# Attention and mixture-of-experts block: third score bank, zeros multiplied at the start, a log-exp first guess for the norms, two gate-product buffers, second-layer sums with tokens on partitions

## The edit

- Scores go through three banks of PSUM instead of two. The attention output and its turned form now share one bank, so the values of the next batch wait for the division of the one before; their matmuls go out after group 6 instead of group 5.
- TensorE multiplies zeros 18 times before its first work, and once after each score matmul of the first batch.
- The reciprocal root of both norms starts from a guess that ScalarE makes with Ln and Exp, followed by five dependent VectorE steps; before it was a bit-trick guess and three Newton rounds, twelve steps.
- The gate product has two buffers. VectorE makes all gate products and ScalarE all squares, of the last experts too; GpSimd no longer takes part in them.
- The second layer takes the activations as the stationary operand (128 tokens) and the weights of all 256 features as the moving one: 24 matmuls of 256 columns for each expert instead of 12 of 512. The sums have tokens on partitions, so the copies and transposes at the end are gone.

```diff
-        hid_sq = sb("hid_sq", [P, T])
-        act = sb("act", [P, T])
+        act = [sb(f"act{n}", [P, T]) for n in range(2)]
...
-        att_out = ps[:, 7, :].rearrange("p (n w) -> p n w", w=VW)[:, :, 0:KVH * (HD + 1)] \
+        att_out = ps[:, 5, :].rearrange("p (n w) -> p n w", w=VW)[:, :, 0:KVH * (HD + 1)] \
             .rearrange("p n (h e) -> p h n e", h=KVH)
+        SCORE_BANK = ((0, 1, 7, 0, 1, 7, 0, 1), (7, 0, 1, 7, 0, 1, 7, 1))
+        EARLY_BANK = (4, 7, 6, 5)
...
+            def last_use(p, n):
+
+                order = SCORE_BANK[1 - p] + SCORE_BANK[p]
+                at = KV + n - 1
+                while order[at] != SCORE_BANK[p][n]:
+                    at -= 1
+                return at - KV
+
             def scores(b, p, n):
 
                 half, g = divmod(n, GROUP)
                 if g == 0:
                     pe.wait_ge(k_pad_ready, KVH * b + half + 1)
                     pe.wait_ge(t1_copied, FILLS * b + half + 1)
-                wait_reuse(pe, s_reduced, KV * b + n - 1)
-                pe.matmul(ps[:, n % 2, :], qT[p][0:QROWS, half, g, :],
+                wait_reuse(pe, s_reduced, KV * b + last_use(p, n) + 1)
+                pe.matmul(ps[:, SCORE_BANK[p][n], :], qT[p][0:QROWS, half, g, :],
                           k_pad[p][0:QROWS, half, :, :].rearrange("p k t -> p (k t)"),
                           start=True, stop=True).then_inc(s_done, 1)
...
-                    wait_reuse(pe, attT_ready, b)
+                    wait_reuse(pe, att_ready, b)
...
+                    if not back:
+                        keep_clock(1)
...
                         turn_shift(b - 1, 1)
                     if late and n == 3:
                         turn_values(b - 2)
-                    if back and n == 5:
-                        values(b - 1, 1 - p, 0)
                     if n == KV - 2:
                         if more:
                             queries(b + 1, 1 - p, 0)
                         turn_shift(b, 0)
-
+                        if back:
+                            values(b - 1, 1 - p, 0)
+
+            def keep_clock(count):
+
+                for _ in range(count):
+                    pe.matmul(ps[:, 5, :], act_hi[0][:, 0:P], act_hi[0][:, 0:HALF], start=True, stop=True)
+
+            pe.wait_ge(zeros_ready, 1)
+            keep_clock(WARM)
             pe.wait_ge(ident_r_ready, 1)
...
-                for h in range(2):
-                    toks = slice(h * HALF, (h + 1) * HALF)
-                    for c in range(C):
-                        for k, (w, a) in enumerate(((w2_hi, act_hi), (w2_hi, act_lo), (w2_lo, act_hi))):
-                            last = pe.matmul(ps[:, 2 * c + h, :], w[p][:, c, :], a[p][:, toks],
-                                             start=first and k == 0, stop=final and k == 2)
-                        if final:
-                            last.then_inc(sums_done, 1)
+                for b in range(B):
+                    for k, (w, a) in enumerate(((w2_hi, act_hi), (w2_hi, act_lo), (w2_lo, act_hi))):
+                        last = pe.matmul(ps[:, b // 2, b % 2 * E_DIM:(b % 2 + 1) * E_DIM], a[p][:, b * P:(b + 1) * P],
+                                         w[p][:, :, :].rearrange("p c d -> p (c d)"),
+                                         start=first and k == 0 and b % 2 == 0, stop=final and k == 2 and b % 2 == 1)
+                    if final and b % 2 == 1:
+                        last.then_inc(sums_done, 1)
...
-            for h in range(2):
-                turn_sums(h)
...
             def act_hi_of(i, j):
                 e = expert(i, j)
                 eng.wait_ge(act_done, e + 1)
                 wait_reuse(eng, l2_done, e - 1)
-                eng.activation(act_hi[j % 2][:, :], act[:, :], ACT.Copy).then_inc(act_hi_ready, 1)
+                eng.activation(act_hi[j % 2][:, :], act[j % 2][:, :], ACT.Copy).then_inc(act_hi_ready, 1)
...
+            def guess_of(n, norm, bs):
+
+                eng.wait_ge(moments_ready, n + 1)
+                eng.activation(ln_log[:, bs], ln_mv[norm][:, bs, 1], ACT.Ln, bias=ln_bias[:, 0:1]).then_inc(log_ready, 1)
+                eng.wait_ge(log_ready, n + 1)
+                eng.activation(ln_guess[:, bs], ln_log[:, bs], ACT.Exp, bias=ln_bias[:, 1:2], scale=-0.5).then_inc(guess_ready, 1)
+
...
+            eng.preload_act_table_set("natural_log_exp_and_others")
+            eng.wait_ge(bias_ready, 2)
+            guess_of(0, 0, slice(0, EARLY))
...
-            experts(FINAL, range(STEPS - 2), range(STEPS - 1))
-            for j, acts, made, count in ((1, act_third, last_acts, 1), (2, act[:, :], act_done, ALL - 2),
-                                         (3, act_last, last_acts, 2)):
-                eng.wait_ge(made, count)
-                eng.wait_ge(l2_done, expert(FINAL, j) - 1)
-                eng.activation(act_hi[j % 2][:, :], acts, ACT.Copy).then_inc(act_hi_ready, 1)
+            experts(FINAL, range(STEPS - 2))
+            square_of(FINAL, 2)
+            for j in range(1, STEPS):
                 w2_hi_of(FINAL, j)
-            for h in range(2):
-                eng.wait_ge(sums_done, C * h + 2)
-                eng.activation(ffnT[:, 1, h * HALF:(h + 1) * HALF], ps[:, 2 + h, :], ACT.Copy).then_inc(ffnT_ready[h], 1)
+                act_hi_of(FINAL, j)
+                if j == 1:
+                    square_of(FINAL, 3)
...
+            def rstd_step(norm, bs, step):
+
+                v, z, t = ln_var[:, bs], ln_guess[:, bs], ln_t[:, bs]
                 if step == 0:
-                    return dve.tensor_scalar(v, ln_mv[n][:, bs, 1], EPS, None, ALU.add)
+                    return dve.tensor_scalar(v, ln_mv[norm][:, bs, 1], EPS, None, ALU.add)
                 if step == 1:
-                    return dve.tensor_scalar(g, v.bitcast(I32), 1, None, ALU.logical_shift_right)
+                    return dve.tensor_tensor(t, z, z, ALU.mult)
                 if step == 2:
-                    return dve.tensor_scalar(y.bitcast(I32), g, -1.0, float(0x5F3759DF), ALU.mult, ALU.add)
-                if step % 3 == 0:
-                    return dve.tensor_tensor(t, y, y, ALU.mult)
-                if step % 3 == 1:
-                    return dve.scalar_tensor_tensor(out=t, in0=t, scalar=-0.5, in1=v, op0=ALU.mult, op1=ALU.mult)
-                return dve.scalar_tensor_tensor(out=y, in0=t, scalar=1.5, in1=y, op0=ALU.add, op1=ALU.mult)
-
-            RSTD_STEPS = 3 + 3 * NEWTON
-
-            def rstd(n, bs, ready):
+                    return dve.scalar_tensor_tensor(out=t, in0=t, scalar=RSTD_FOLD ** -2, in1=v, op0=ALU.mult, op1=ALU.mult)
+                if step == 3:
+                    return dve.scalar_tensor_tensor(out=t, in0=t, scalar=-10.0 / 3.0, in1=t, op0=ALU.add, op1=ALU.mult)
+                return dve.scalar_tensor_tensor(out=ln_rstd[norm][:, bs], in0=t, scalar=5.0, in1=z, op0=ALU.add, op1=ALU.mult)
+
+            RSTD_STEPS = 5
+
+            def rstd(norm, bs, guess, ready):
                 for step in range(RSTD_STEPS - 1):
-                    link(rstd_step(n, bs, step))
-                rstd_step(n, bs, RSTD_STEPS - 1).then_inc(ready, 1)
+                    if step == 1:
+                        dve.wait_ge(guess_ready, guess + 1)
+                    link(rstd_step(norm, bs, step))
+                rstd_step(norm, bs, RSTD_STEPS - 1).then_inc(ready, 1)
...
-            def activation(i, j, act):
+            def gated(i, j):
 
                 e, p, slot = expert(i, j), j % 2, (SHARED + j) % AHEAD
                 dve.wait_ge(squared, e - SHARED + 1)
-                dve.wait_ge(gate_bc_loaded[p], 16 * turn(i, j))
-                dve.wait_ge(act_ready, e)
-                dve.tensor_tensor(act, hid[:, slot, :], gate_bc[p][:, :], ALU.mult).then_inc(act_done, 1)
-
-            def activation_lo(i, j, act):
+                if isinstance(i, int) and i == FINAL and j >= 2:
+                    gates, loaded, fills = gate_last[j - 2], gate_last_loaded[j - 2], 1
+                else:
+                    gates, loaded, fills = gate_bc[p][:, :], gate_bc_loaded[p], turn(i, j)
+                dve.wait_ge(loaded, 16 * fills)
+                dve.wait_ge(act_ready, e - 1)
+                dve.tensor_tensor(act[p][:, :], hid[:, slot, :], gates, ALU.mult).then_inc(act_done, 1)
+
+            def activation_lo(i, j):
+                p = j % 2
                 dve.wait_ge(act_hi_ready, expert(i, j) + 1)
-                dve.tensor_tensor(act_lo[j % 2][:, :], act, act_hi[j % 2][:, :].bitcast(F32), ALU.subtract) \
+                dve.tensor_tensor(act_lo[p][:, :], act[p][:, :], act_hi[p][:, :].bitcast(F32), ALU.subtract) \
                    .then_inc(act_ready, 1)
 
-            def activations(i, j):
-                activation(i, j, act[:, :])
-                activation_lo(i, j, act[:, :])
-
-            activation_lo(0, -1, act[:, :])
+            activation_lo(0, -1)
             dve.wait_ge(gateT_done, 2)
```

(135 more changed lines are left out.)

25 lines of the change are left out of this document (8 added, 17 removed).

## The computation

```python
def _L0_xattn_ref(q, k, v):            # 32 query heads, 8 key heads, width 8
    scores = jnp.einsum('bkgsd,bktd->bkgst', qh, kh) / scale
    weights = jax.nn.softmax(scores, axis=-1)
    out = jnp.einsum('bkgst,bktd->bkgsd', weights, vh)

def _L0_ffn_ref(hidden_tensor, Wr, br, W1, W2, Ws1, Ws2):
    idx, w = _route(xf, Wr, br)        # sigmoid, best 4 of 8 groups, best 6 experts, weights scaled by 2.5
    gate = jnp.zeros((T, E), w.dtype).at[jnp.arange(T)[:, None], idx].add(w)
    def step(acc, ew):
        w1, w2, g = ew                 # w1 128x256, w2 256x128, g one gate per token
        h = jnp.square(jax.nn.relu(xf @ w1.T)) @ w2.T
        return (acc + g[:, None] * h, None)
    acc, _ = jax.lax.scan(step, jnp.zeros_like(xf), (W1, W2, gate.T))
    shared = jnp.square(jax.nn.relu(hidden_tensor @ Ws1.T)) @ Ws2.T
    return shared + acc

x = x + _L0_xattn_ref(_layernorm(x), ctx_512, ctx_512)
x = x + _L0_ffn_ref(_layernorm(x), Wr, br, W1, W2, Ws1, Ws2)
```

## Baseline

| what | value |
|---|---|
| time, median of 3 | 310.44 us (310.42 to 310.83) |
| the profiled execution | 310.7 us |
| its span | 308.9 us |
| TensorE matmul, busy | 278.7 us (90%) |
| TensorE weight load, busy | 202.6 us (66%) |
| VectorE, busy | 187.7 us (61%) |
| ScalarE, busy | 187.2 us (61%) |
| GpSimd, busy | 136.5 us (44%) |
| PE on the chain of waits that ended last | 67% |
| VectorE on that chain | 20% |

### Its profile

The page is one execution under the profiler, slowest core; times in us unless marked ns, Lnnn a source line. Parts: engine busy times, 40 slices in busy tenths (PEclk is TensorE's granted clock), DMA queues, the critical chain, the costliest instruction groups (busy, mean ns, idle before and its releaser), DMA issues.

```text
span 308.9 us, 4499 instructions
## 1 busy us (share of the span) xinstructions
PE 278.7 (90%) x1296; PEld 202.6 (66%) x1296; DVE 187.7 (61%) x343; ACT 187.2 (61%) x291; POOL 136.5 (44%) x187
## 2 busy tenths in 40 slices
PE   0479989999978898999999999999999999999594
PEld 0335545555535576878888888888888888887464
DVE  4997877777975879066635344353443534539935
ACT  5346786777876454468767576665766757655131
POOL 3655577656225145145333334333343243419930
PEclk9999999999999999999999999999999999999799
DMA  5910000000003001645554444443445434740103
GB/s 173 250 34 1 0 4 0 2 0 0 0 1 87 17 0 34 182 132 176 197 169 136 132 145 131 170 134 120 154 135 168 135 121 155 255 148 22 34 2 136
DMA packets 16430, 30.05 MB, mean 97 GB/s; under 512 B 2368, under 2 KB 11200, under 8 KB 16288
## 3 DMA queue, kind: packets, MB, share of 16 engines
q1 hardware_dynamic: 16272, 29.69, 30.5%
q10 hardware_dynamic: 144, 0.20, 0.2%
HBM read 28.70 MB, written 1.18 MB: 97 GB/s over the span
## 4 chain that ended last, share of the span: by engine, by line
PE 67%; DVE 20%; issue 4%; DMA 3%; ACT 3%; POOL 2%; POOLq 0%; DVEq 0%; SPq 0%; ACTq 0%
PE ps L488 26%; PE ps L458 24%; PE ps L334 5%; PE ps L365 4%; DVE shift L854 4%; PE ps L354 4%; DVE act_lo L1072 2%; DMA gate_bc<-gate_scratch 2%; DVE act L1068 1%; DVE ln_t L800 1%; PE ps L323 1%; DMA x_all<-x_in 1%; PE ps L343 1%; DVE ln_rstd L803 1%; DVE ln_t L802 1%
## 5 line engine op out<-in xcount | busy, mean ns | idle before, releaser
L1072 DVE TENSOR_TENSOR act_lo<-act,act_hi 128x1024 fp32r<-128x1024 f32 x31 | 41.2, 1329 | 75.7 <-ACT act_hi L661 74.7
L1166 POOL TENSOR_TENSOR w_lo<-w_raw,w_hi 128x256 fp32r<-128x256 f32 x32 | 36.5, 1139 | 62.0 <-ACT w_hi L631 62.0
L488 PE MATMUL ps<-act_hi,w_hi 128*128 128x512 f32 x136 | 54.2, 399 | 4.9 <-DVE act_lo L1072 4.6
L488 PE MATMUL ps<-act_lo,w_hi 128*128 128x512 f32 x136 | 53.9, 396 | 0.0
L488 PE MATMUL ps<-act_hi,w_lo 128*128 128x512 f32 x136 | 53.7, 395 | 0.0
L458 PE MATMUL ps<-xT_hi,w_hi 128*128 128x512 f32 x128 | 50.9, 397 | 0.0
L854 DVE TENSOR_REDUCE shift<-ps 128x4 f32<-128x512 f32 x64 | 43.0, 680 | 12.5 <-PE ps L334 12.1
L458 PE MATMUL ps<-xT_lo,w_hi 128*128 128x512 f32 x128 | 50.6, 396 | 0.0
L458 PE MATMUL ps<-xT_hi,w_lo 128*128 128x512 f32 x128 | 50.6, 396 | 0.0
L1171 POOL TENSOR_TENSOR w_lo<-w_raw,w_hi 128x256 fp32r<-128x256 f32 x34 | 30.4, 893 | 45.2 <-ACT w_hi L636 45.2
L1068 DVE TENSOR_TENSOR act<-probs,gate_bc 128x1024 f32<-128x1024 f32 x29 | 39.6, 1367 | 11.0 <-DMA gate_bc<-gate_scratch 8.2
(11 more groups left out here) (130 smaller groups left out, 374.7 us busy)
## 6 DMA issues: line engine op xcount, KB each, us to landing
gate_bc<-gate_scratch SPq DMA_DIRECT2D x30, 512.0 KB, 3.7
w_raw<-w_in SPq DMA_DIRECT2D x68, 128.0 KB, 2.1
v_all<-v_in SPq DMA_DIRECT2D x1, 1024.0 KB, 9.7
krep<-gate_scratch SPq DMA_DIRECT2D x2, 512.0 KB, 4.6
out<-x_all SPq DMA_DIRECT2D x4, 256.0 KB, 2.2
x_all<-x_in SPq DMA_DIRECT2D x1, 768.0 KB, 5.0
krep<-krep_in SPq DMA_DIRECT2D x4, 144.0 KB
x_all<-x_in SPq DMA_DIRECT2D x1, 256.0 KB, 3.2
```

The lines of the kernel that those rows point to most:

```text
L488: last = pe.matmul(ps[:, 2 * c + h, :], w[p][:, c, :], a[p][:, toks], start=first and k == 0, stop=final and k == 2)
L1072: dve.tensor_tensor(act_lo[j % 2][:, :], act, act_hi[j % 2][:, :].bitcast(F32), ALU.subtract) \
L1166: pool.tensor_tensor(lo[:, :, :], w1_raw[j % 2][:, :, :], hi[:, :, :].bitcast(F32), ALU.subtract) \
```

## Forecast, written ahead of the run

TensorE bounds the experts; attention mixes TensorE, VectorE and ScalarE, and chains of other engines decide both ends. 310.4 - 1.7 - 1.4 - 2.2 - 2.5 + 4.4 - 6.2 - 2.2 = 298.6 us, range 292.5 to 305.

## Timing with the edit

Faster: a run takes 2.9% less time than it did.

The changed kernel takes 301.55 us (median of 4 runs, 300.31 to 303.58) against 310.43 us (median of 4, 310.19 to 310.83): a ratio of 0.971, 95% interval 0.9674 to 0.9746. The prediction was 298.6 us, range 292.5 to 305.

The account below looks back on a forecast made before the run.

Parts of the forecast that it names:

- The norm: First norm at the start, second norm on the chain: five steps beside Ln and Exp save 1.7 and 1.4 us.
- the bank: Attention scores: a third bank recovers perhaps a third of the 1.5 us a batch stands above its work, 2.5 us.
- the tail: Last experts, where TensorE waits for an activation's low part: two buffers and undisturbed VectorE give back 6.2 us.
- The multiplied zeros: Early attention: multiplying zeros brings TensorE's fast matmul pace forward, though VectorE's maxima hold much of that stretch; 2.2 us saved.
- The second layer: Experts: 24 matmuls of 256 columns take 2.8 to 3.05 us; 0.13 us more per expert, 4.4 us added.
- The rival: Second layer: 191 ns weight loads do not hide, 1.8 us more per expert, about 355 us; slower given 0.06.
- The end: After the last experts: the transposes and late adds shrink to one add, 2.2 us saved.

## Afterwards

### Why the prediction came close, and which of its steps missed

The kernel went from 310.43 to 301.55 us, and the prediction of 298.6 us had the direction right. The norm, the bank and the tail were mis-sized, the first too small and the other two too large. That the total came within 3 us is partly luck: the norm gave 2.1 us more than it was given, and the bank and the tail together 4.4 us less.

**Main cause of the gain: the shorter norm.** With the twelve VectorE steps put back in place of five steps after Ln and Exp, the kernel took 306.75 us, 5.2 us more, which is over half of the measured 8.9 us; the intervals of the ratios (0.984 to 0.9896 against 0.9674 to 0.9746) are clear of each other. The traces agree: against a run with the shorter norm and the full clock in the same stretch, the first values come 3.4 us later, and the normed tokens of the second norm 4.7. The prediction gave both norms 3.1 us and so missed this step: it priced the first norm's chain before the first tokens and the second norm's chain, and left out the norm of the other six batches, whose steps stand between VectorE's maxima of the first batch. Those twelve steps took 4.2 us before (three of them 0.83 to 0.96 us each), the five take 1.4. VectorE paces that stretch: the eighth maxima start at 19.9 us after, 23.0 before, and 22.9 with the twelve steps put back. The three long steps before and the maxima behind them:

```profile
15.50 0.96 DVE L796 TENSOR_SCALAR ln_i<-ln_var 128x6 int32<-128x6 int32 x1
...
18.92 0.90 DVE L802 SCALAR_TENSOR_TENSOR ln_t<-ln_t,ln_var 128x6 f32<-128x6 f32 x1
...
20.34 0.83 DVE L803 SCALAR_TENSOR_TENSOR ln_rstd<-ln_t,ln_rstd 128x6 f32<-128x6 f32 x1
...
23.00 1.28 DVE L854 TENSOR_REDUCE shift<-ps 128x4 f32<-128x512 f32 x2
```

The last two steps and the maxima after:

```profile
17.88 0.63 DVE L810 SCALAR_TENSOR_TENSOR ln_t<-ln_t 128x6 f32<-128x6 f32 x1
...
19.85 0.17 DVE L811 SCALAR_TENSOR_TENSOR ln_rstd<-ln_t,ln_guess 128x6 f32<-128x6 f32 x1
19.93 1.28 DVE L864 TENSOR_REDUCE shift<-ps 128x4 f32<-128x512 f32 x2
```

The chain ahead of the first tokens, which the prediction did price, gave 2.45 us at its end and 0.62 us at the first scores, since two 0.29 us copies fell beside GpSimd's products and took 1.1 us each. The page "SBUF — State Buffer" of the Trainium skill (section "SBUF: two separate sides") says that VectorE and GpSimd share a pair of ports, which one of them holds for a whole instruction while a VectorE instruction that needs it waits. These rows agree: a copy takes 0.29 us alone and 1.1 us beside a GpSimd product, and with the twelve steps put back two steps of 0.91 and 0.82 us end within 0.03 us of GpSimd's product.

**The multiplied zeros** were given 2.2 us. Without them the kernel took 303.06 us, 1.5 us more, with overlapping intervals (0.9695 to 0.9767); in the profiled runs the first values came 1.5 us later (27.77 and 26.29) and the third second-layer block 1.3 us later (131.26 and 129.96). But the kernel after's profiled execution had a granted clock of 0.59 and 0.56 from 26 to 30 us; against a run whose program differs only in the last experts, and which had the full clock there, that block came 2.6 us later (128.66). So an effect of 1.3 to 2.6 us is likely, which holds the 2.2, and it is not proven by the time. They don't act where VectorE paces, in the first batch: its eighth maxima came at 19.6 us without them. They act in the second, where 512-column matmuls lasted 0.63 us until 29 us.

**The third score bank** was given 2.5 us, a third of the gap between a batch's work and its length. With two banks the kernel took 302.91 us, 1.4 us more with overlapping intervals, and the batches in the middle were no longer for it (8.74 us against 8.91); in the traces, at the same clock, the first values came 0.7 us later and the last 1.3. From the second values to the last ones the whole change gained 0.5 us (4.1 to 4.6). The step that missed is the assumption that part of the idle time of a batch was waiting for a bank; most of it was not. What bounds those batches was not tried.

**The second layer** was given 4.4 us at 0.13 us for each of 34 experts. It measured 0.11 us: 2.87 us for 24 matmuls of 256 columns against 2.76 for 12 of 512, so 3.8 us over the 34, 2.9 of them in the loop's 26. The inference from spacings of 60, 80 and 230 ns held: 119.5 ns, between the bounds of 117 and 127. The rival, weight loads of 191 ns that don't hide, would have taken the kernel to 355 us; the loads still last 193 ns, and matmuls start every 119.5. On this the page "TensorE: Matmul & The Clock Gate" of the Trainium skill (section "LDWEIGHTS (loading the stationary operand)") puts a load's time in ns at its columns over 1.2, that is 107 ns for 128 columns. The rows of this profile differ, with 193 ns for a load, but the spacing of 119.5 ns is as it would be if loads of 107 ns hid behind the matmuls.

**The end** was given 2.2 us and measured 2.5: 5.7 us from the last second-layer matmul to the end became 3.2. Set against the 3.8 us that the form costs, that leaves about 1.3 us of net loss by the traces; with the old form put back the kernel took 301.19 us, too close to tell.

**The tail** was given 6.2 us and measured 2.3, or 2.9 with its six blocks' 0.7 us put to the second layer. This is the largest miss, and its cause is shown. The prediction expected two gate-product buffers to remove the wait. They did not: VectorE's queue now holds the gate product of one expert ahead of the low part of the expert before it; that gate product needs a square, and ScalarE's queue holds this square behind a high part that waits for the second layer at 280.2 us. TensorE stood still for 2.07 us, and the 96 matmuls behind took 13.45 instead of 11.5 us. With this one square issued earlier the tail took 17.31 instead of 21.42 us and the kernel 298.7 us (ratio 0.9605, 0.9584 to 0.9627). That tail is 6.4 us shorter than before, so the prediction's 6.2 us was the right size for the waits; it had wrong that two buffers alone would end them. That 298.7 us is also the predicted total is luck, as other terms missed. In the order in which it was issued the second buffer earned nothing: with one buffer and the low part straight after its own gate product, the kernel took 301.08 us (a tail of 20.14 us, 3.71 us from one gate product to the next). With the square early, two buffers let the blocks follow at 2.87 us, 2.4 us faster than the kernel with one.

By exclusion, and so argued more than shown, what shortened the tail by 3.5 us with one buffer (20.14 against 23.68) is that GpSimd no longer makes squares and gate products there, and with that VectorE's pace: VectorE's 1024-column products took 2.8 to 3.4 us beside GpSimd's before, and take 1.2 to 1.5 us now. From the tail before:

```profile
280.19 3.27 POOL L1298 TENSOR_TENSOR q_lo<-k_parts,gate_bc 128x1024 f32<-128x1024 f32 x1
...
281.33 3.21 DVE L1068 TENSOR_TENSOR act<-probs,gate_bc 128x1024 f32<-128x1024 f32 x1
```

### What to carry to other kernels

Small dependent steps between larger ones on the engine that sets the pace cost their full time, and some of them beside GpSimd's products five times their usual time (0.15 to 0.17 us alone, 0.8 to 0.96 beside them): count every place where they stand, not only the one on the chain at the start. When an engine gets a second buffer, write down the order of its queue and of the queue that feeds it; an instruction issued ahead of its need can hold back the one that is needed, and a single square moved in the queue was worth 2.9 us. Here a pause of TensorE of 2.07 us was followed by a stretch at half clock in three of four profiled executions, at a cost of 1.5 us (96 matmuls in 13.45 us against 11.97 in the fourth), and pauses of 0.6 us cost nothing more.

### What the runs showed of the hardware

The granted clock after a pause: after 2.07 us of rest, TensorE started at full pace, 256-column matmuls 0.12 us apart from 285.3 us, fell to half pace within a microsecond (0.21 us apart from 285.96), and came back by 289. These are stretches of the kernel after, with busy times of PE, PEld, DVE, ACT and POOL, then the granted clock (1.00 is 2.4 GHz, 0.50 is 1.2 GHz):

```profile
283.00:285.00 2.00, 0.02 (x1) 0.00 (x0) 1.95 (x2) 1.96 (x4) 1.12 (x1) 1.00 0.04 15
285.00:287.00 2.00, 1.91 (x11) 1.94 (x12) 1.92 (x2) 0.85 (x1) 0.54 (x1) 0.69 0.19 55
287.00:289.00 2.00, 2.00 (x12) 2.00 (x11) 1.87 (x2) 0.00 (x0) 0.00 (x0) 0.50 0.09 23
289.00:291.00 2.00, 2.00 (x18) 2.00 (x18) 0.12 (x1) 1.22 (x2) 0.72 (x1) 0.96 0.00 0
```

The slow stretch does not follow every pause of this length: with two score banks and without the zeros a pause of 2.07 to 2.08 us came too, and the clock behind it fell to 0.50 and 0.53; with the twelve norm steps put back it came too, and the clock stayed at 1.00.

The same instructions need not see the same clock in two executions. From 26 to 30 us the kernel after's profiled run was at 0.59 and 0.56 (eight value matmuls in 1.93 us), while the run with one square issued earlier in the last experts, whose first half is the same program, was at 1.00 (1.07 us for the eight) and 1.3 us ahead at the third second-layer block (128.66 against 129.96). This is a likely reason, with the stretch in the tail, why four runs of the kernel after spread from 300.3 to 303.6 us where those of the kernel before stay within 0.7 us.

The 18 zeros did run from 1.3 us on, but TensorE then rested from 7.8 to 10.7 us, and its matmuls from 12.9 to 16.1 us were at half pace again; with four of the eight zeros between the scores done, full pace came at 16.1 us, where without any zeros it came only at about 30 us. Which of the two groups of zeros is needed was not tried. The granted clock has to be read with the durations: without the zeros the profile has it at 1.00 from 24 to 28 us, where 512-column matmuls last 0.63 us and start 0.43 us apart, the pace of a clock of 0.50.
